# Last step of a fused GNN: both halves of z in banks of their own, both resets first, x into both halves of z h on GpSimd

## The edit

It touches the last step alone. The z gate of that step is made in halves: PE makes half 0 wholly in `z_ps` (state part, then input part), then half 1 wholly in the bank `fold_ps`, which is otherwise free by then, and raises `z_made` for each. ACT waits for each half on its own, and makes half 1 in place in `fold_ps`. DVE does both resets ahead of the state of the step in front. POOL adds x to `p_buf` in half 1 too, once DVE's product (z h of half 1) is there, and DVE's two instructions for the result of half 1 become one. The diff below gives, in this order, the two banks of z, PE's `slot`, ACT's `last_z_and_n`, DVE's `last_state` and `slot`, and POOL's `slot`. In `last_state` the other reads of `z_ps` in half 1 become `half_z(1)`.

```diff
+        def half_z(part):
+            return (z_ps if part == 0 else fold_ps[:, 0, :])[:, half(part)]
...
-                    product(z_ps[:, :], whh, hT[:, l, j], 1, last=False)
+                    if final(kind, t):
+                        for part in range(2):
+                            product(half_z(part), whh, hT[:, l, j, :, half(part)], 1, last=False)
+                            product(half_z(part), wgi[:, l], agg[:, :, half(part)], 1, first=False).then_inc(z_made, 1)
+                    else:
+                        product(z_ps[:, :], whh, hT[:, l, j], 1, last=False)
...
-                if live(kind, t):
+                if live(kind, t) and not final(kind, t):
                     product(z_ps[:, :], wgi[:, l], agg, 1, first=False).then_inc(z_made, 1)
...
 -                act.wait_ge(z_made, steps_to(b, t))
-                for target, part in ((z_buf[:, t % 2, half(0)], 0), (z_ps[:, half(1)], 1)):
-                    nc.scalar.activation(target, z_ps[:, half(part)], ACT.Sigmoid,
+                for target, part in ((z_buf[:, t % 2, half(0)], 0), (half_z(1), 1)):
+                    act.wait_ge(z_made, steps_to(b, t) + part)
+                    nc.scalar.activation(target, half_z(part), ACT.Sigmoid,
...
                  dve.wait_ge(q_ready, steps_to(b, t) + 1)
-                dve.wait_ge(xt_loaded[j], loads_to(b + t // STEPS))
-                nc.vector.tensor_tensor(half_n(1), x_out[:, j, second], half_n(1), ALU.subtract).then_inc(w_made, 1)
-                dve.wait_ge(w_made, 1)
-                dve.wait_ge(halves_made, 1)
-                nc.vector.tensor_tensor(x_out[:, j, second], p_buf[:, p, second], half_n(1), ALU.add).then_inc(h_ready, 1)
+                dve.wait_ge(p_ready, steps_to(b, t) + 1)
+                nc.vector.tensor_tensor(x_out[:, j, second], p_buf[:, p, second], half_n(1),
+                                        ALU.subtract).then_inc(h_ready, 1)
...
                      if final(kind, t):
-                        last_reset(b, t, 0)
+                        for part in range(2):
+                            last_reset(b, t, part)
...
-                if final(kind, t):
-                    last_reset(b, t, 1)
-                elif live(kind, t):
+                if live(kind, t) and not final(kind, t):
                     reset(b, t)
...
 +                    if final(kind, t):
+
+                        pool.wait_ge(halves_made, 1)
+                        nc.gpsimd.tensor_tensor(p_buf[:, p, half(1)], p_buf[:, p, half(1)], x_out[:, j, half(1)],
+                                                ALU.add).then_inc(p_ready, 1)
```

More of the change, by code:

```diff
@@ L157, in gnn_program @@
         lo_ready, zh_made, p_ready, result_ready = sem("lo_ready"), sem("zh_made"), sem("p_ready"), sem("result_ready")
-        w_made, halves_made = sem("w_made"), sem("halves_made")
+        halves_made = sem("halves_made")
         block = ctx.enter_context(nc.Block())
@@ L406, in last_z_and_n @@
             def last_z_and_n(b, t):
-                act.wait_ge(z_made, steps_to(b, t))
-                for target, part in ((z_buf[:, t % 2, half(0)], 0), (z_ps[:, half(1)], 1)):
-                    nc.scalar.activation(target, z_ps[:, half(part)], ACT.Sigmoid,
+                for target, part in ((z_buf[:, t % 2, half(0)], 0), (half_z(1), 1)):
+                    act.wait_ge(z_made, steps_to(b, t) + part)
+                    nc.scalar.activation(target, half_z(part), ACT.Sigmoid,
                                          bias=bias_rz[:, 1:2], scale=1 / WSCALE).then_inc(z_ready, 1)
@@ L543, in last_state @@
                 dve.wait_ge(z_ready, steps_to(b, t) + 1)
-                nc.vector.tensor_tensor(p_buf[:, p, second], z_ps[:, second], h32[:, l, j, second],
+                nc.vector.tensor_tensor(p_buf[:, p, second], half_z(1), h32[:, l, j, second],
                                         ALU.mult).then_inc(halves_made, 1)
@@ L549, in last_state @@
                 dve.wait_ge(n_ready, steps_to(b, t) + 1)
-                nc.vector.scalar_tensor_tensor(half_n(1), z_ps[:, second], 1.0, r_buf[:, 1 - p, second],
+                nc.vector.scalar_tensor_tensor(half_n(1), half_z(1), 1.0, r_buf[:, 1 - p, second],
                                                ALU.subtract, ALU.mult).then_inc(q_ready, 1)
```

## What the kernel has to compute

```
h = maximum(layernorm(x), 0)
for i in range(3):
    m    = h @ weight[i]
    aggr = einsum('bst,bsd->btd', adj != 0, m)
    gi, gh = aggr @ w_ih.T + b_ih,  h @ w_hh.T + b_hh
    r = sigmoid(i_r + h_r);  z = sigmoid(i_z + h_z)
    n = tanh(i_n + r * h_n)
    h = (1 - z) * n + z * h
out = x + h
```

## Baseline

| | us |
|---|---|
| median of 3 runs | 443.25 |
| lowest and highest | 443.21 and 443.45 |
| the profiled execution, its own time | 443.27 |
| its span, from the first to the last instruction | 441.1 |
| PE busy | 424.3 (96%) |
| DVE, ACT, POOL busy | 343.7, 344.1, 332.6 |

### One profiled run, no edit

How to read it: one execution, slowest core, us unless ns; L and a number is a source line. 1 busy time by engine, 2 the same in 40 slices (tenths; PEclk the granted TensorE clock), 3 DMA queues, 4 the chain that set the end, 5 groups by cost and what they waited for, 6 DMA issues and landing times.

```text
span 441.1 us, 8311 instructions
## 1 busy us (share of the span) xinstructions
PE 424.3 (96%) x2508; PEld 213.7 (48%) x2508; DVE 343.7 (78%) x734; ACT 344.1 (78%) x616; POOL 332.6 (75%) x308
## 2 busy tenths in 40 slices
PE   3689999999999999999999999999999999999995
PEld 1245454545454555545454545455554545454542
DVE  4878787788878879787887879778887878776665
ACT  4678887888778887788778888788877888776764
POOL 2467778877898687977878787987779778787554
PEclk9699999999999999999999999999999999999999
DMA  6539752697427853288334865268642674334431
GB/s 244 120 80 206 169 120 74 146 211 153 119 80 171 218 112 102 76 214 201 94 105 118 191 170 116 71 162 226 135 119 71 176 208 92 97 94 105 90 71 71
DMA packets 120254, 59.51 MB, mean 135 GB/s; under 512 B 103472, under 2 KB 103856, under 8 KB 120240
## 3 DMA queue, kind: packets, MB, share of 16 engines
q1 hardware_dynamic: 119808, 58.61, 54.7%
q10 hardware_dynamic: 432, 0.72, 0.5%
HBM read 25.76 MB, written 8.39 MB: 77 GB/s over the span
## 4 chain that ended last, share of the span: by engine, by line
PE 92%; DVE 3%; ACT 2%; POOL 1%; DMA 1%; issue 0%; ACTq 0%; DVEq 0%; POOLq 0%
PE n_ps L274 9%; PE agg_ps L287 9%; PE n_ps L276 9%; PE n_ps L275 9%; PE r_ps L276 9%; PE r_ps L275 9%; PE r_ps L274 9%; PE z_ps L274 9%; PE z_ps L276 9%; PE z_ps L275 9%; ACT normed_ps L372 1%; DMA x_nat<-in_x 1%; DVE shift L507 1%; POOL rstd L673 1%; DVE stats L494 1%
## 5 line engine op out<-in xcount | busy, mean ns | idle before, releaser
L710 POOL TENSOR_TENSOR p_buf<-z_buf,h 128x512 f32<-128x512 f32 x96 | 121.0, 1261 | 7.4 <-ACT z_buf L398 6.3
L694 POOL TENSOR_TENSOR hT<-h,hT 128x512 f16<-128x512 f32 x64 | 74.0, 1157 | 64.1 <-ACT hT L426 64.1
L571 DVE SCALAR_TENSOR_TENSOR n_ps<-z_buf,n_ps 128x512 f32<-128x512 f32 x95 | 66.1, 696 | 54.5 <-ACT n_ps L403 53.6
L403 ACT ACTIVATE n_ps<-n_ps,w_raw 128x512 f32<-128x512 f32 x95 | 62.9, 662 | 36.7 <-PE n_ps L276 36.7
L393 ACT ACTIVATE r_buf<-r_ps,bias_rz 128x512 f32<-128x512 f32 x96 | 65.9, 687 | 22.6 <-PE r_ps L276 18.1
L578 DVE TENSOR_TENSOR h<-p_buf,n_ps 128x512 f32<-128x512 f32 x94 | 64.6, 687 | 16.7 <-POOL p_buf L710 14.5
L530 DVE TENSOR_TENSOR aggT<-agg_ps,aggT 128x512 f16<-128x512 f32 x96 | 65.9, 686 | 14.0 <-ACT aggT L389 12.2
L604 DVE SCALAR_TENSOR_TENSOR n_ps<-n_ps,bias_hn,r_buf 128x512 f32<-128x512 f32 x95 | 71.4, 752 | 0.0
L398 ACT ACTIVATE z_buf<-z_ps,bias_rz 128x512 f32<-128x512 f32 x95 | 64.8, 682 | 1.5
L372 ACT ACTIVATE normed_ps<-x_nat,shift,rstd 128x128 f32<-128x128 f32 x128 | 57.7, 456 | 7.6 <-DVE shift L507 6.4
L287 PEld LDWEIGHTS agg_ps<-adj,nat 128*128 128x128 f16 x768 | 51.2, 98 | 25.3 <-issue 3.1
(11 more groups left out here) (83 smaller groups left out, 809.9 us busy)
## 6 DMA issues: line engine op xcount, KB each, us to landing
x_nat<-in_x SPq DMA_DIRECT2D x32, 256.0 KB, 2.9
adj_raw<-in_adj SPq DMA_DIRECT2D x32, 256.0 KB, 3.0
x_out<-in_x_t SPq DMA_DIRECT2D x32, 256.0 KB, 2.8
out<-x_out SPq DMA_DIRECT2D x31, 256.0 KB, 2.0
nat<-hT SPq DMA_TRANSPOSE x64, 3.1
hT<-nat SPq DMA_TRANSPOSE x32, 3.2
w_raw<-in_packed ACTq DMA_DIRECT2D x1, 384.0 KB, 4.8
w_raw<-in_packed ACTq DMA_DIRECT2D x1, 195.0 KB, 3.6
```

The costliest lines, as they stand in the source:

```text
L571: nc.vector.scalar_tensor_tensor(n_ps[:, p, :], z_buf[:, p, :], 1.0, n_ps[:, p, :], ALU.subtract, ALU.mult).then_inc(q_ready, 1)
L694: nc.gpsimd.tensor_tensor(hT[:, l + 1, j, 1, :], h32[:, l + 1, j, :], hT[:, l + 1, j, 0, :], ALU.subtract).then_inc(lo_ready, 1)
L710: made = nc.gpsimd.tensor_tensor(p_buf[:, p, cols], z_buf[:, p, cols], h32[:, l, j, cols], ALU.mult)
```

## On the chip

The kernel needs nearly the same time, 0.17% less.

| | before | with the change |
|---|---|---|
| median of 22 runs each, us | 443.35 | 442.62 |
| lowest and highest | 442.98 and 443.64 | 442.08 and 442.82 |
| the profiled execution, its own time and its span | 443.27, 441.1 | 442.69, 440.6 |

The ratio of the times is 0.9983, with a 95% interval of 0.9977 to 0.9989: a gain of 0.75 us, between 0.49 and 1.02. Zero lies outside the interval. The gain lies just under the 0.2% (0.89) that the forecast named as its bound, and the interval reaches over it. The forecast was 442.47, and 0.78 under the median of before; the difference of the medians is 0.73.

What follows compares the result with a forecast made beforehand. PE held 92% of the chain, but only the last 7 us could change. A gain of 0.86 there less 0.06 for the stores made 0.80: from 443.27 to 442.47 us, own range 442.36 to 442.60, wider range 442.20 to 442.80.

Steps and rivals of the forecast that it cites:

- PE, the z gate in halves: Last step on PE: twelve half matmuls cost 0.02 at most, hidden; the first z sigmoid starts at 434.66 and ends 0.64 earlier.
- DVE, both resets first: Last step on DVE: reset 1 ends 0.58 to 0.6 earlier, tanh of half 1 at 436.21, idle 0.37 gone, store's 0.40 covered.
- DVE's spacings: Last step on DVE: starts 0.40 apart behind a reset, 0.59 behind the 512-column state, 0.36, 0.34 and 0.33 between small instructions.
- POOL and the new wait: Last step on POOL: third instruction runs 436.76 to 437.48 without extra waiting; DVE's last starts at 437.58, ends at 438.00.
- the rival in which POOL is late: POOL's third instruction starts 0.15 behind the second's end, not 0.04 ahead: 0.19 more, 442.66; chance 0.10.
- The sum of 0.86: End of DVE's last instruction in the last step moves from 438.86 to 438.00, a gain of 0.86.
- The three parts need one another: Last step: gain only 0.2 with z as before, 0.47 with x left on DVE, 0.46 with the resets' order as before.
- The two last stores: Last tile's stores: results end 0.41 apart, before 0.80; transfers overlap by about 0.1, charged 0.06, bounds 0 and 0.39.
- Slower: Rival: DVE and POOL exclude each other in the last step; strictly in turn the end is 440.09, time 444.5; chance 0.04.
- Stores in series: Rival: the last store's transfer waits for all of the other's, 0.39 more, 442.80; chance 0.05.
- A part missing: Rival: one of the three parts in the last step fails to come early, a gain of 0.2, 443.1; chance 0.03.
- A little more: Rival: over 0.2% gain, about 442.3, if stores don't meet, DVE also ends last, or a run falls low; chance 0.24.

## Looking back

### Why the prediction was right, and where it was not

Each step, with times of the profile after reduced by the 0.28 that the execution started late:

- **PE, the z gate in halves.** Forecast: first z sigmoid at 434.66, 0.64 earlier, and the n gate behind it not delayed. It was 434.95 - 0.28 = 434.67, and the second at 435.32 (forecast 435.31). The n gate's first matmul started at 435.56 - 0.28 = 435.28, as before. Right.
- **DVE, both resets first.** Forecast: the tanh of half 1 at 436.21; it was 436.49 - 0.28 = 436.21. The idle time ahead of q of half 1 is gone, as said. The store of the step in front was given 0.40 later (436.51 - 0.28 = 436.23, and 435.83 before), and SP was free again for the store of half 0, as said. Right.
- **DVE's spacings.** This is the step that failed, by a small size. I took 0.36 between z h and q of half 0, and between the two q, as what DVE's queue costs. In the profile after it is 0.33 for both (436.40, 436.73, 437.06). By the rows the 0.36 of before was not the queue but a wait that left no idle time to be seen. DVE's q of half 0 started at 436.51, 0.03 behind the end of the tanh that it reads, 436.03 + 0.45 = 436.48:

```profile
436.03 0.45 ACT L414 ACTIVATE n_ps<-n_ps,w_raw 128x256 f32<-128x256 f32 x1
```

  DVE's z h in front of it stood in the same way behind the z sigmoid of half 1 (435.67 + 0.44 = 436.11, then 436.15). The kernel with z whole has the 0.36 again (436.29, 436.65), and its tanh of half 0 ended at 436.18 + 0.45 = 436.63. No run tells this wait from the other thing that differs between 0.36 and 0.33, the bank that z h reads (`z_ps` or `fold_ps`). With 0.33, DVE alone would have started its last instruction at 437.72 - 0.28 = 437.44, 0.07 earlier than the forecast's 437.51, and POOL was behind it by 0.16 (shown by leaving x out) and not by 0.07. The end moved by 0.02 only, since POOL set it.
- **POOL and the new wait.** Forecast: third instruction 436.76 to 437.48, DVE's last at 437.58, end at 438.00. It was 436.77, 437.50, 437.60 and 438.02. The choice of no pause ahead of it (0.04 of overlap, not 0.15) held, and so the rival in which POOL is late is out. The sum of 0.86 became 0.84.
- **The three parts need one another.** Said for three kernels with ends of 438.64, 438.39 and 438.40, that is D 4.63, 4.38 and 4.39; they were 4.64, 4.31 and 4.39. The middle one, with x on DVE, is off by the same spacings, 0.07.
- **The two last stores.** This term of the sum was too large. I charged 0.06 for an overlap of their transfers, and the tail grew by 0.02. The result of half 0 came 0.07 earlier than forecast and that of half 1 0.02 later, so they lay 0.50 apart (437.80 and 438.30) and not 0.41, and the transfers did not meet. The windows of the profile after have a dip between them:

```profile
438.80:439.00 0.20, 0.00 (x0) 0.00 (x0) 0.00 (x0) 0.00 (x0) 0.00 (x0) 0.50 1.06 358
439.00:439.20 0.20, 0.00 (x0) 0.00 (x0) 0.00 (x0) 0.00 (x0) 0.00 (x0) 0.50 0.41 123
439.20:439.40 0.20, 0.00 (x0) 0.00 (x0) 0.00 (x0) 0.00 (x0) 0.00 (x0) 0.50 0.81 282
```

  Even 0.33 apart the tail was 2.31, 0.03 over before. The mechanism is there, 0.33 over the change when both start at once, but it costs little at the distances that this change reaches. Where between 0 and 0.33 apart the price rises was not measured.
- **The size.** The last step became 0.82 shorter, where 0.80 was forecast. That this is so near is in part luck: DVE's end was 0.02 late and the charge for the stores 0.04 too high, and the two misses cancel in part. The times give 0.75 with an interval of 0.49 to 1.02. The forecast of 442.47 came out 0.15 low, inside the range. Of that, 0.08 is the time it was counted from (443.27, where the median of before is 443.35 over 22 runs), and 0.07 is the difference of the medians (0.73, where 0.80 was forecast), which is less than the half width of the interval.
- **The rivals.** "Slower", by DVE and POOL excluding each other, showed no trace: 0.33 between DVE's instructions with POOL busy, 0.41 to 0.43 long. "Stores in series" is out by the tail, 0.02 longer; even given together they cost 0.33. "A part missing" is out by the first two points above. "A little more" had two conditions; the stores did not meet, but POOL and not DVE ended last.

### What to carry to other kernels

In a chain over several engines, parts that each gain next to nothing alone (here 0, 0.09 and 0.21) can gain several times their sum together (0.84), because each one only moves the end to the next wait; so write out the times of every engine with all parts in, and take parts away one by one, not the other way round. A distance between two instructions is what the queue costs only if the input of the second had been there for longer: look at what it reads before using the distance as a price. And count from an event close to the edit, since the scatter of the program's start (0.28 here) was a third of the gain.

### What the runs showed that I had not expected

- A wait of 0.16 for POOL left 0.07 of idle time on DVE, and the chain of waits named DVE's own queue as its cause. Records of consecutive DVE instructions overlap here by about 0.08 (0.41 long, 0.33 apart), so a wait shows that much less than it costs.
- The part of an execution that lies around the span goes with the length of POOL's queue in the last step: 2.13 to 2.16 in the median without the third instruction, 2.05 to 2.08 with it, 1.84 with one more. The cause is open.
- Two stores of 128 KB whose results came 0.33 apart, given by two engines, ran back to back at full load, and the tail was 2.31, where it was 2.28 with the results 0.80 apart. Given at once they made it 2.63.
